# Three-layer field-interaction network on one core: the pairs of layer 1 renumbered, and fewer, longer transfers for the rotated rows and the slices of x0

**Profiler page.** One profiled execution on the slowest core, in us unless ns is written; L12 is line 12 of the kernel. 1 busy time (PEld: TensorE's weight loads), 2 busy tenths in 40 slices (PEclk: granted clock), 3 DMA queues, 4 the chain that ended last, 5 costly groups with the idle time before them and its releaser, 6 DMA issues.

```text
span 1286.9 us, 12593 instructions
## 1 busy us (share of the span) xinstructions
PE 1214.3 (94%) x4080; PEld 773.3 (60%) x4080; DVE 1104.6 (86%) x740; ACT 735.1 (57%) x863; POOL 896.0 (70%) x452
## 2 busy tenths in 40 slices
PE   0489999999999999999999999999999999999978
PEld 0146666666666666666666666666666666666645
DVE  1279999999999689999999869999999959999870
ACT  1146666656566466656566456665666546666541
POOL 6558778777777568777877658787877748555541
PEclk9899999999999999999999999999999999999987
DMA  6677776677677657767677557767667737763310
GB/s 189 157 181 179 178 166 160 160 173 168 156 161 158 147 124 177 157 159 163 158 170 167 139 117 171 166 153 178 158 159 168 172 78 181 160 168 86 91 37 0
DMA packets 144760, 192.73 MB, mean 150 GB/s; under 512 B 74738, under 2 KB 80182, under 8 KB 136374
## 3 DMA queue, kind: packets, MB, share of 16 engines
q1 hardware_dynamic: 128078, 177.15, 58.2%
q10 hardware_dynamic: 6376, 12.14, 3.5%
q0 software_dynamic: 10240, 2.64, 2.3%
HBM read 179.55 MB, written 12.32 MB: 149 GB/s over the span
## 4 chain that ended last, share of the span: by engine, by line
PE 89%; DMA 4%; DVE 2%; issue 2%; ACT 1%; POOL 1%; SPq 1%; DVEq 0%; ACTq 0%
PE z L357 39%; PE z L369 9%; PE z L371 9%; PE z L381 9%; PE z L401 7%; PE z L390 7%; PE z L392 7%; DMA x_spread<-x_dram 2%; PE z L417 1%; PE z L427 1%; DVE prod L505 1%; PE z L419 1%; DMA x_rot<-x_dram 1%; POOL gathered L312 1%; DMA x_dram<-x 1%
## 5 line engine op out<-in xcount | busy, mean ns | idle before, releaser
L323 POOL TENSOR_TENSOR lo<-prod,hi 128x2048 fp32r<-128x2048 f32 x128 | 589.5, 4606 | 279.5 <-ACT hi L607 278.6
L357 PE MATMUL z<-prod,w_sb 128*128 128x512 f32 (+1 forms) x1216 | 554.9, 599 | 57.7 <-DVE prod L505 57.7
L505 DVE TENSOR_TENSOR prod<-x_slice,x_spread 128x2048 f32<-128x2048 f32 x224 | 511.0, 2281 | 15.2 <-DMA x_spread<-x_dram 12.3
L357 PEld LDWEIGHTS z<-prod,w_sb 128*128 128x128 f32 (+1 forms) x1216 | 233.3, 192 | 293.1 <-issue 279.3
L312 POOL DMA_INDIRECT gathered<-table,idx x320 | 306.3, 957 | 84.4 <-issue 74.3
L607 ACT CAST hi<-prod 128x2048 fp32r<-128x2048 f32 x128 | 243.7, 1904 | 160.7 <-DVE prod L505 158.5
L522 DVE TENSOR_TENSOR half_lo<-half_prod,half_hi 128x1024 fp32r<-128x1024 f32 x192 | 233.9, 1218 | 89.4 <-ACT half_hi L615 89.4
L615 ACT CAST half_hi<-half_prod 128x1024 fp32r<-128x1024 f32 x192 | 194.3, 1012 | 116.2 <-DVE half_prod L514 115.4
L514 DVE TENSOR_TENSOR half_prod<-x_slice,x_spread 128x1024 f32<-128x1024 f32 x192 | 235.1, 1225 | 1.3
L369 PE MATMUL z<-hi,w_lo 128*128 128x512 f32 x512 | 217.4, 425 | 8.0 <-ACT hi L607 8.0
L371 PE MATMUL z<-hi,w_hi 128*128 128x512 f32 x512 | 203.8, 398 | 0.0
(11 more groups left out here) (26 smaller groups left out, 353.2 us busy)
## 6 DMA issues: line engine op xcount, KB each, us to landing
x_spread<-x_dram SPq DMA_DIRECT2D x64, 1024.0 KB, 7.3
x_spread<-x_dram SPq DMA_DIRECT2D x160, 256.0 KB, 7.4
x_rot<-x_dram SPq DMA_DIRECT2D x96, 320.0 KB
x_rot<-x_dram SPq DMA_DIRECT2D x96, 240.0 KB
x_dram<-x ACTq DMA_DIRECT2D x64, 128.0 KB, 4.8
x_left<-x_dram SPq DMA_DIRECT2D x32, 240.0 KB
gathered<-table,idx POOLq DMA_INDIRECT x320, 4.7
x_dram<-gathered SPq DMA_DIRECT2D x32, 80.0 KB, 7.5
```

What stands on the lines that cost most here:

```text
L323: nc.gpsimd.tensor_tensor(lo[:, slot], prod[:, PROD_SLOT[at]], hi[:, slot], ALU.subtract).then_inc(lo_made[layer, g], 1)
L357: mm = nc.tensor.matmul(z[layer][:], w, prod[0:rows, slot, k, :], start=(start and k == 0), stop=(stop and c == chunks[-1]))
L505: nc.vector.tensor_tensor(prod[0:ROWS0 if layer == 0 else P, slot, 0:len(chunks), :], left, right, ALU.mult).then_inc(made[layer, g], 1)
```

**Timings so far.**

- time, median of 3: 1285.81 us (1282.98 to 1288.01)
- time of the profiled execution: 1288.68 us
- its span: 1286.9 us
- TensorE (PE) busy: 1214.3 us (94%)
- VectorE (DVE) busy: 1104.6 us (86%)
- GpSimd (POOL) busy: 896.0 us (70%)
- ScalarE (ACT) busy: 735.1 us (57%)
- queue q1, that of SyncE: 128078 packets, 177.15 MB, 58.2% of 16 DMA engines' span
- mean granted TensorE clock: 0.984

**Reference program.**

```python
e = jnp.stack([tbl_0[ids[:, 0]], ..., tbl_38[ids[:, 38]]], axis=1)      # 1024 x 39 x 16
x0 = xk = e
for idx, (W, b) in enumerate(params):                                   # 3 layers, 128 outputs each
    z = jnp.einsum('bhd,bkd,hks->bsd', x0, xk, W) + b[None, :, None]
    z = jax.nn.relu(z)
    if idx != n_layers - 1:
        half = z.shape[1] // 2
        xk = z[:, :half, :]
        direct.append(z[:, half:, :])
    else:
        direct.append(z)
logit = jnp.sum(jnp.concatenate(direct, axis=1), axis=-1)
h = jnp.concatenate([logit, dense_ctx], axis=1)
h = jnp.maximum(h @ W_top1 + b_top1, 0.0)
h = jnp.maximum(h @ W_top2 + b_top2, 0.0)
y = h @ W_top3
```

**Modification.** In layer 1 delta was cut as chunk = delta // 3, block = delta % 3; it becomes block = delta // 7, chunk = delta % 7, and the weights are laid out to match. The rotated rows that one partition needs for a group then lie behind each other in DRAM, so one transfer of 120 partitions takes the place of three of 40 partitions (for group 0 one of 8 KB per partition instead of 2 KB pieces). The five slices of x0_spread are loaded by two transfers, slices 0 and 1 and slices 2, 3 and 4, instead of five; each waits until the last slice of its part has been copied out two tiles back. The bytes of each tile stay as they were.

```diff
+SLICES = ((0, 1), (2, 3, 4))
...
-        slice_landed = [[sem(f"slice{i}_landed{k}") for i in range(NI)] for k in range(2)]
+        slice_landed = [[sem(f"slices{part}_landed{k}") for part in range(len(SLICES))] for k in range(2)]
...
                     c0, n = chunks_of(0, g)[0], len(chunks_of(0, g))
-                    for r in range(REP0):
-                        rows = slice(r * PADDED, (r + 1) * PADDED)
-                        src = bass.AP(x0_dram, (t * SAVED_ROWS + REP0 * c0 + r) * COLS,
-                                      [[COLS, PADDED], [REP0 * COLS, n], [1, COLS]])
-                        sp.dma_start(x0_rot[rows, c0:c0 + n, :], src).then_inc(rot_landed[g], 16)
-
-            def spread_x0(t, slices):
-                for i in slices:
-                    if t >= 2:
-                        sp.wait_ge(slice_made, SLICE_NUMBER[t, 2, i] + 1)
-                    src = bass.AP(x0_dram, (t * SAVED_ROWS + i) * COLS, [[0, C], [NI * COLS, R], [1, COLS]])
-                    sp.dma_start(x0_spread[:, t % 2, i, :], src).then_inc(slice_landed[t % 2][i], 16)
+                    src = bass.AP(x0_dram, (t * SAVED_ROWS + c0) * COLS,
+                                  [[CH0 * COLS, REP0], [COLS, PADDED], [1, n * COLS]])
+                    sp.dma_start(x0_rot[:, c0:c0 + n, :].rearrange("p c n -> p (c n)"), src).then_inc(
+                        rot_landed[g], 16)
+
+            def spread_x0(t, part):
+                i0, n = SLICES[part][0], len(SLICES[part])
+                if t >= 2:
+                    sp.wait_ge(slice_made, max(SLICE_NUMBER[t, 2, i] for i in SLICES[part]) + 1)
+                src = bass.AP(x0_dram, (t * SAVED_ROWS + i0) * COLS, [[0, C], [NI * COLS, R], [1, n * COLS]])
+                sp.dma_start(x0_spread[:, t % 2, i0:i0 + n, :].rearrange("p i n -> p (i n)"), src).then_inc(
+                    slice_landed[t % 2][part], 16)
...
-                    dve.wait_ge(rot_landed[g], 16 * REP0 * (s + 1))
+                    dve.wait_ge(rot_landed[g], 16 * (s + 1))
...
-                        act.wait_ge(slice_landed[t % 2][g], 16 * (t // 2 + 1))
+                        act.wait_ge(slice_landed[t % 2][0 if g in SLICES[0] else 1], 16 * (t // 2 + 1))
...
-        c, r = divmod(delta, REP0)
+        r, c = divmod(delta, CH0)
```

More of the change, by code:

```diff
@@ L287, in _ @@
                 if s < TILES:
-                    spread_x0(s, (0, 1))
+                    spread_x0(s, 0)
                     spread_x1(s)
@@ L292, in _ @@
                 if s < TILES:
-                    spread_x0(s, (2, 3, 4))
+                    spread_x0(s, 1)
                 if 0 <= s - 1 < TILES:
```

**Forecast.** TensorE, without idle time from 120 to 1200 us, was taken as the bound, so only pipeline filling could gain: some 3 us, plus 1 and 0.5 us, 4.5 us off 1285.8, giving 1281.3 us, between 1275 and 1288 us.

**Effect.** New time over old: 1.1853, so slower.

| | before | changed |
|---|---|---|
| time, median | 1285.9 us (1282.98 to 1288.01) | 1523.87 us (1520.76 to 1527.44) |
| ratio to before, 95% interval | | 1.1853 [1.1818, 1.1888] |
| span of the profiled execution | 1286.9 us | 1519.0 us |
| TensorE busy | 1214.3 us (94%) | 1283.3 us (84%) |
| mean granted TensorE clock | 0.984 | 0.937 |

The kernel became 18.5% slower. Per tile that is (1519.0 - 1286.9) / 32 = 7.3 us. It moved the same 192.7 MB in fewer packets, and over the longer span it kept the DMA engines less busy. Of the 232.1 us that the span grew by, 163.1 us are idle time of TensorE; for the other 69.0 us it was busy longer with the same 4080 matmuls, at the lower granted clock. How much of these 69.0 us lay on the path to the end, no run separates.

A forecast was written before the change was run, and what follows sets the result against it.

The forecast's parts named there:

- The change can give nothing back in the steady part: From 120 to 1200 us TensorE has no idle time and rotated rows have some 20 us of slack: no gain there.
- The strongest way to the other side: Layer 1's 120 long pieces, 3 by 40, spread badly over 16 DMA engines; rows late, every step stretched, about 1400 us.
- Slower: Whole kernel: the outcome beyond the within-0.5% band on the slow side, chance 0.09.
- Some 3 us sooner in the first tile, 1.5 more in the next two: Pipeline filling: fewer issues about 1.9 us, longer packets 1 us; then second tile 1 us, next tile 0.5 us.
- The later wait for the merged slices only uses up slack: Slices loaded about a step ahead; waiting for the last slice of a part only uses slack, no loss counted.
- the 4.5 us of the prediction: Whole kernel: summed gain of the first tile, second tile and next tile, 4.5 us off 1285.8 us.

**Why the prediction was wrong.**

**The main cause.** The one transfer that took the place of three has a source of 3 by 40 pieces, and only 3 of the 16 DMA engines carried it. With nothing changed but the order of these two counts in the transfers of layer 1 (40 by 3, with the partitions renumbered to match), the kernel fell from 1523.87 to 1287.78 us, and the DMA engines moved 252 instead of 89 GB/s while the first rotated rows were under way. In the changed kernel exactly 3 packets were in progress for 40.8% of the time from 600 to 700 us; before, for 5.0%. One such transfer makes 4 increments on its semaphore, three of them at its end; of 40 by 3, or of 40 pieces as before, it makes 11. The Trainium skill states the rule in DMA: Bandwidth & Descriptors, section Why a DMA increments its semaphore by 16 and not by 1: a transfer runs on the largest number of engines up to 16 that divides the slowest dimension (of a size above 1) of both sides. By that rule 120 partitions against 3 give 3 engines, 120 against 40 give 10 and 40 against 40 give 10; the trace agrees, with 3 packets at a time in the first case (40.8%) and 10 a frequent count in the other two (14.7% and 13.2%).

**"The change can give nothing back in the steady part": the step that failed.** The prediction summed only what fewer issues and longer packets save while the pipeline fills, and had no term for how a source is addressed; from 120 to 1200 us it saw some 20 us of slack between the issue of the rotated rows and the product that reads them. There was slack, but less: before, the rows for the product at 634.95 us had landed 12.0 us ahead of it, and slice 2, landed at 636.63 us and copied at 640.94, only 4.3 us. On three engines all of it was used up. A step took 43 us instead of 36, TensorE, full before, was idle 11% of the time from 120 to 1480 us, and the time rose by 18.5%.

**How that reached the end.** By the count of 3 each of three engines got 560 KB of a tile's rotated rows and 80 KB of x0_left, the left factor of layer 1. The second group's rows landed 37 us after their issue, and VectorE waited 5.05 us for them in that step, and 4.7 to 6.4 us in 25 of the 29 steps from step 3 on. The transfers behind them use these engines too. Slices 0 and 1, issued at 626.35 us, were there for ScalarE at 651.05, 24.7 us later: 13 of their 16 increments came by 631.40 us, the last three from 650.61 on. SyncE stood for 16.26 us at the issue of two small saves (1.31 us before), so that slices 2 to 4 left only at 650.52 us. ScalarE waited 6.41 and 5.22 us for slices in the step, and the chain that ended last runs through these waits; how much VectorE's wait for the rows would have cost alone, no run tells. With only the larger of the two groups sent on 3 engines, the 24.7 us shrank to 18.3, SyncE's stand to 10.22 us and VectorE's wait to 1.53 us at most, and the time was 1360.05 us. That SyncE stands because its queue to the full engines takes no more is a reading and not shown: it fits that the stand ended at 650.5 us, between the landing of the last rotated rows (649.80) and that of slices 0 and 1 (651.03), but no run tried it by itself.

**The strongest way to the other side** was that the long pieces, addressed as 3 by 40, spread badly over the engines, that the rotated rows no longer arrive between issue and use, and that every step is stretched, to about 1400 us. This mechanism was the right one, the late rows included. What it left out is that everything behind the rows comes late as well, and its price was less than half: 114 us over before, where 238 were measured. Slower had been given a chance of 0.09. The trace of before could have raised it: x0_left had been loaded as 3 by 40 all along. Each of its transfers makes 4 increments there, and one, issued at 605.16 us, took until 616.97 us for 240 KB.

**"Some 3 us sooner in the first tile, 1.5 more in the next two": it came out the other way.** In the changed kernel the second group's first product started at 52.18 us instead of 41.48, and TensorE was busy 41.3 us up to 120 us instead of 62.4, so that an estimated 21 us of the loss arose in the filling. In a kernel with the same few issues, spread over more engines, and the slices in five transfers the two first products started at 33.73 and 36.65 us, where they had started at 38.17 and 41.48, and the time was 1282.15 us, 3.9 us under the 1286.03 us of before beside it (ratio 0.996 [0.9948, 0.9972]). That this lies near the 4.5 us of the prediction is in part luck: the products started 4.4 and 4.8 us sooner instead of 3, and this kernel also moves x0_left from 3 engines to more, which the change did not.

**"The later wait for the merged slices only uses up slack": right in the steady part, wrong in the filling.** With nothing but the slices merged the kernel took 1293.04 us, 0.53% [0.37%, 0.69%] more. TensorE was still full from 120 us on, but busy 4.1 us less up to there, and the span grew by 4.2 us.

**What to carry to other kernels.**

Before several transfers are merged into one, look at the outermost count of both sides: here 3 by 40 cost 18.5%, and 40 by 3, with the same bytes and pieces, 0.26%. A fall of the DMA share together with a longer time (here from 0.63 to 0.71 down to 0.54) points at transfers on few engines. The transfer to look at may stand ahead of the one that is waited for. Where the profile gives no releaser for a wait, the time of the last increment on the semaphore can settle it. In a pipeline whose main engine is full in the steady part, count that engine's busy time while the pipeline fills: a merged transfer that lands as a whole can cost there what fewer issues gain.

**What the runs showed of the hardware that had not been expected.**

- While three engines carried the rotated rows in pieces of 8 KB, the core's DMA moved 81 GB/s, gathers included (an estimate of 27 GB/s for each of the three). With the pieces on more engines it moved 189 to 205 GB/s (2 KB pieces, before) and 252 GB/s (8 KB pieces, 40 by 3).
- A transfer on all engines lands with the slowest of them: behind the rotated rows, 13 of the 16 increments of slices 0 and 1 came within 5.1 us of the issue, the last three after 24.3 to 24.7 us.
- Two issues on SyncE that take 1.31 us together took 16.26 us, and 18.17 us with the slices in five transfers, where the transfers ahead of them ran on three engines.
- A loss stays where the bytes would fit. With only the larger group of rotated rows on three engines, the busiest engines carry an estimated 704 KB a step, 19% less than in the changed kernel; the time was still 75 us above the 1284.76 us of before beside it, nearly a third of the loss.
- TensorE had the full clock (1.00) from 120 to 1200 us before. In the changed kernel, with idle stretches in between, it was granted 0.91 to 0.99 in the four windows of 120 us that were read, and the same matmuls took 69.0 us longer.
